# A kernel of eight fused transformer stages: the first attention's keys folded away, the second attention unrolled, the third's loads reordered, the last ranking in six groups

## The edit

First attention: the scores are taken as (xn Wq + bq) against (ctx Wk + bk) without making keys. Once, at the start, the product of Wq and the transpose of Wk ("mix") and two bias terms are made; then a slot computes xn mix, and scores against the raw context. The term of a row that the key's bias adds is summed by VectorE ("dot") and put into the offset of the exponential. Second attention: the loops are unrolled, the context has two buffers, ScalarE normalises x, VectorE makes the fold of x, and GpSimd only that of the context. Third attention: the wait for the scattered results of the experts moves from the end of their stage to behind the first weight loads of the next, and the mask's rows are made in three parts. Last stage: groups of batches (0, 4), (4, 8), (8, 10), (10, 12), (12, 14), (14, 16) for five before, and the scatter of batch 10 is put ahead of the inner barrier.

```diff
@@ -269,8 +273,9 @@
             def slot(b, u):
                 if live(b + 3):
 
-                    g.wait_ge(v_mm, b + 2)
-                    fr.root(g, b + 3, 1 - u)
+                    fr.rstd_of(g, b + 3, 1 - u)
+                    g.wait_ge(s_mm, b + 2)
+                    fr.context(g, b + 3, 1 - u)
             slots(g, slot)
...
@@ -278,9 +283,15 @@
             v.sem_inc(o_used, 2)
             fr.stats(v, 0, 0)
             fr.stats(v, 1, 1)
+            v.wait_ge(q_in, 64)
+            v.tensor_copy(bk_all[:], bk[:].unsqueeze(2).broadcast_to([P, C, P])).then_inc(bk_rdy, 1)
             fr.normalised(v, 0, 0)
             fr.normalised(v, 1, 1)
-            v.wait_ge(q_in, 32)
+            v.wait_ge(along_mm, 1)
+            v.tensor_scalar(along[:], bankC[0].rearrange("p c d -> p (c d)")[:, 0:D], scale, None, ALU.mult)
+            v.tensor_scalar(both[:], bankC[0][:, 1, 0:1], scale, None, ALU.mult)
+            v.tensor_scalar(far[:], bankC[0][:, 1, 1:1 + C], 1.0, None, ALU.mult).then_inc(along_rdy, 1)
+            v.wait_ge(along_rdy, 1)
 
             def add_up(b, u):
...
@@ -297,8 +308,12 @@
                 if live(n):
                     v.wait_ge(q_mm, n + 1)
                     for c in range(C):
-                        last = v.tensor_scalar(qT[:, nu, c], bankB[nu][:, c], bq[:, c:c + 1], scale, ALU.add, ALU.mult)
+                        last = v.tensor_scalar(qT[:, nu, c], bankB[nu][:, c], far[:, c:c + 1], scale, ALU.add, ALU.mult)
                     last.then_inc(q_rdy, 1)
+                    for c in range(C):
+                        last = v.scalar_tensor_tensor(xq[:, nu, c], fr.xn[:, nu, c], 1.0, along[:], ALU.mult, ALU.mult,
+                                                      accum_out=dot[:, nu, c:c + 1])
+                    last.then_inc(dot_rdy, 1)
                 if live(b):
                     v.wait_ge(p_rdy, b + 1)
...
@@ -317,22 +332,23 @@
                     fr.normalised(v, b + 3, nu)
                 if live(n):
                     v.wait_ge(s_mm, n + 1)
-                    v.tensor_reduce(nm[:, nu, :], bankB[nu], AX.X, ALU.max, negate=True).then_inc(nm_rdy, 1)
+                    v.tensor_reduce(top[:, nu], bankB[nu], AX.X, ALU.max).then_inc(nmx_rdy, 1)
+                    v.wait_ge(nmx_rdy, n + 1)
+
+                    v.scalar_tensor_tensor(off[:, nu], dot[:, nu], both[:], top[:, nu], ALU.add, ALU.add).then_inc(off_rdy, 1)
+                    v.wait_ge(off_rdy, n + 1)
+                    v.scalar_tensor_tensor(nm[:, nu], dot[:, nu], both[:], off[:, nu], ALU.add, ALU.subtract).then_inc(nm_rdy, 1)
             slots(v, slot)
             add_up(B - 1, (B - 1) % 2)
 
         @block.scalar
         def _(a):
+            a.wait_ge(mix_mm, 1)
+            a.activation(mix[:], bankC[1], ACT.Copy).then_inc(mix_rdy, 1)
             fr.turned(a, 0, 0)
...
@@ -348,20 +364,29 @@
 
         @block.tensor
         def _(pe):
+            pe.wait_ge(q_in, 64)
+            product(pe, lambda m: bankC[1][:, m], lambda k, m: wqT[:, k, chunk(m)], lambda k: wkT[:, k]).then_inc(mix_mm, 1)
+            for m in range(C):
+                for k in range(C):
+                    pe.matmul(bankC[0][:, 1, 1 + m:2 + m], wkT[:, k, chunk(m)], bq[:, k:k + 1], start=(k == 0), stop=(k == C - 1))
+            pe.wait_ge(bk_rdy, 1)
+            for k in range(C):
+                pe.matmul(bankC[0][:, 1, 0:1], bk_all[:, k], bq[:, k:k + 1], start=(k == 0), stop=(k == C - 1))
+            for k in range(C):
+                last = pe.matmul(bankC[0][:, 0], bk_all[:, k], wqT[:, k], start=(k == 0), stop=(k == C - 1))
+            last.then_inc(along_mm, 1)
             fr.turn(pe, 0, 0)
-            pe.wait_ge(q_in, 32)
+            pe.wait_ge(mix_rdy, 1)
 
             def slot(b, u):
                 n, nu = b + 1, 1 - u
                 if live(n):
...
+                        pe.wait_ge(w_in, 32)
                     pe.wait_ge(fr.cT_rdy, n + 1)
-                    product(pe, lambda m: bankC[nu][:, m], lambda k, m: wk[:, k, chunk(m)],
-                            lambda k: fr.cT[:, nu, k]).then_inc(k_mm, 1)
                     product(pe, lambda m: bankA[nu][:, m], lambda k, m: fr.cT[:, nu, k, chunk(m)],
                             lambda k: wv[:, k]).then_inc(v_mm, 1)
                 if live(b + 2):
@@ -373,9 +398,8 @@
                     transpose4(pe, bankC[u], pr[:, u], env.ident[:]).then_inc(pT_mm, 1)
                 if live(n):
                     pe.wait_ge(q_rdy, n + 1)
-                    pe.wait_ge(k_rdy, n + 1)
                     product(pe, lambda m: bankB[nu][:, m], lambda k, m: qT[:, nu, k, chunk(m)],
-                            lambda k: kT[:, nu, k]).then_inc(s_mm, 1)
+                            lambda k: fr.cT[:, nu, k]).then_inc(s_mm, 1)
                 if live(b):
                     pe.wait_ge(v_rdy, b + 1)
...
@@ -1288,17 +1314,17 @@
         def _(sp):
...
                 load_weight(sp, t[:], w[n], w_in)
+            sp.dma_start(ctx_in[:, 1], cv[1]).then_inc(c_in[1], 16)
             for t, n in ((inner, "inner"), (rot, "rot"), (own, "own")):
                 sp.dma_start(t[:], w[n]).then_inc(s_in, 16)
-            with sp.Fori(1, B) as b:
-
-                sp.wait_ge(cs_rdy, b)
-                sp.wait_ge(cw_mm, b)
-                sp.dma_start(ctx_in[:], cv[bass.ds(b, 1)].rearrange("b p c d -> p (b c) d")).then_inc(c_in, 16)
+            for b in range(2, B):
+                sp.wait_ge(cs_rdy, b - 1)
+                sp.wait_ge(cw_mm, b - 1)
+                sp.dma_start(ctx_in[:, b % 2], cv[b]).then_inc(c_in[b % 2], 16)
 
         @block.gpsimd
...
-
-                g.tensor_tensor(dst[:, 0], src[:, 0], src[:, 1], ALU.add)
-                return g.tensor_tensor(dst[:, 1], src[:, 0], src[:, 1], ALU.subtract)
-
-            def fold_x(b):
-                g.wait_ge(xn_rdy, b + 1)
-                if not (isinstance(b, int) and b == 0):
-                    g.wait_ge(fx_mm, b)
-                halves(xs, xn).then_inc(xs_rdy, 1)
+                if b >= 1:
+                    g.wait_ge(xn_rdy, b)
+                ln_rstd(g, ch, mv, rstd, env.mhalf, env.eps5).then_inc(root_rdy, 1)
+                g.wait_ge(root_rdy, b + 1)
+                for c in range(C):
+                    ins = g.tensor_scalar(shift[:, c:c + 1], mv[:, c, 0:1], rstd[:, c:c + 1], -1.0, ALU.mult, ALU.mult)
+                ins.then_inc(rstd_rdy, 1)
 
             def fold_c(b):
-                g.wait_ge(c_in, 16 * b + 16)
-                if not (isinstance(b, int) and b == 0):
+                g.wait_ge(c_in[b % 2], 16 * (b // 2) + 16)
+                if b >= 1:
                     g.wait_ge(fc_mm, b)
-                halves(cs, ctx_in).then_inc(cs_rdy, 1)
+                g.tensor_tensor(cs[:, 0], ctx_in[:, b % 2, 0], ctx_in[:, b % 2, 1], ALU.add)
+                g.tensor_tensor(cs[:, 1], ctx_in[:, b % 2, 0], ctx_in[:, b % 2, 1], ALU.subtract).then_inc(cs_rdy, 1)
 
             norm(0)
-            fold_x(0)
             fold_c(0)
             norm(1)
-            fold_x(1)
             fold_c(1)
 
             def body(b, one, two):
                 if two:
+                    fold_c(b + 2)
                     norm(b + 2)
-                    fold_x(b + 2)
-                    fold_c(b + 2)
             trailing(g, body)
 
...
@@ -1348,11 +1367,12 @@
             def stats(b):
                 ln_stats(v, ch, env.x[:, b], st, mv, env.scrap).then_inc(st_rdy, 1)
 
-            def apply(b):
-                v.wait_ge(rstd_rdy, b + 1)
-                if not (isinstance(b, int) and b == 0):
-                    v.wait_ge(xs_rdy, b)
-                ln_apply(v, xn, env.x[:, b], mv, rstd).then_inc(xn_rdy, 1)
+            def fold_x(b):
+                v.wait_ge(xn_rdy, b + 1)
+                if b >= 1:
+                    v.wait_ge(fx_mm, b)
+                v.tensor_tensor(xs[:, 0], xn[:, 0], xn[:, 1], ALU.add)
+                v.tensor_tensor(xs[:, 1], xn[:, 0], xn[:, 1], ALU.subtract).then_inc(xs_rdy, 1)
 
             def first(b):
...
@@ -1388,6 +1408,7 @@
                     ins = v.match_replace(rep[:, c], top[:, c], corr[:, c], BIG)
                 ch.link(ins)
                 if two:
+                    v.wait_ge(xn_rdy, b + 2)
                     stats(b + 2)
                 v.wait_ge(ex_rdy, b + 1)
                 for c in range(C):
...
@@ -1408,8 +1429,6 @@
                                           own[:].unsqueeze(2).broadcast_to([P, 8, KD]),
                                           mix[:, c].unsqueeze(1).broadcast_to([P, 8, KD]), ALU.mult)
                 ins.then_inc(blk_rdy, 1)
-                if two:
...
@@ -1421,6 +1440,8 @@
                 v.wait_ge(o_mm, b + 1)
                 v.scalar_tensor_tensor(env.x[:, b], bank(7), env.tg[:, 1:2], env.x[:, b], ALU.mult, ALU.add).then_inc(x_rdy, 1)
                 if two:
+                    fold_x(b + 2)
+                if two:
                     ch.end(EACH)
             trailing(v, body)
```

(90 more changed lines are left out.)

27 lines of the change are left out of this document (11 added, 16 removed).

## The computation

```python
x = x + tanh(g_xattn[0]) * L0_xattn(layernorm(x), ctx, Wq, bq, Wk, bk, Wv, bv)
x = x + tanh(g_ffn[0])   * L0_ffn(...)          # heads, experts
x = x + tanh(g_xattn[1]) * L1_xattn(layernorm(x), ctx, ctx, wq, wk, wv, wo)
x = x + tanh(g_ffn[1])   * L1_ffn(...)          # routed experts
x = x + tanh(g_xattn[2]) * L2_xattn(layernorm(x), ctx, mask, Wq, Wkv, Wproj, bproj)
x = x + tanh(g_ffn[2])   * L2_ffn(...)
x = x + tanh(g_xattn[3]) * L3_xattn(...)
x = x + tanh(g_ffn[3])   * L3_ffn(...)          # top 1 of 8 experts

def L0_xattn(q_in, k_v, Wq, bq, Wk, bk, Wv, bv):
    q, k, v = q_in @ Wq + bq, k_v @ Wk + bk, k_v @ Wv + bv
    return softmax(q @ k.T * scale) @ v

def L1_xattn(queries, keys, values, wq, wk, wv, wo):
    Q, K, V = heads(queries @ wq), heads(keys @ wk), heads(values @ wv)   # 16 heads of 16
    corr = irfft(rfft(Q) * conj(rfft(K)))       # over the 256 rows
    w = softmax(top_k(corr, 5))                 # per column
    return sum_i(w[i] * V rolled by idx[i] within its head) @ wo
```

## The kernel as it stood

| what | us |
|---|---|
| time, median of 3 (range) | 3088.42 (3076.74 to 3089.12) |
| the profiled execution, its span | 3081.97, 3080.2 |
| first attention, first load issued to the next stage's first | 30.62 to 193.86 |
| the same, 45 to 180 us: TensorE busy, VectorE, ScalarE, GpSimd | 135.00, 75.03, 42.22, 19.14 of 135 |
| second attention, first load to the next stage's | 1254.77 to 1503.03 |
| the same, 1275 to 1480 us: TensorE busy, VectorE, ScalarE, GpSimd | 182.67, 174.45, 99.97, 65.02 of 205 |
| last scatter of the routed experts issued; first instruction of the third attention | 1761.40; 1771.24 |
| third attention, to the next stage's first load | 1771.24 to 2210.50 |
| last stage, row scatters after its inner barrier (12 of them) | 2756.91 to 2776.87 |

### One profiled run, no edit

The page is one execution under the profiler, slowest core; times in us unless marked ns, Lnnn a source line. Parts: engine busy times, 40 slices in busy tenths (PEclk is TensorE's granted clock), DMA queues, the critical chain, the costliest instruction groups (busy, mean ns, idle before and its releaser), DMA issues. The chain is left out here.

```text
span 3080.2 us, 58324 instructions
## 1 busy us (share of the span) xinstructions
PE 2833.9 (92%) x20827; PEld 2264.9 (74%) x20828; DVE 1718.6 (56%) x4482; ACT 1223.4 (40%) x2343; POOL 620.7 (20%) x964
## 2 busy tenths in 40 slices
PE   7979999999999799888799879999799998978998
PEld 6866666666666688777688756666588887867998
DVE  4547777777776111588686567777422217861111
ACT  1325555555555121344344524454433324442221
POOL 1111111211111000233275511111000004551111
PEclk9989999999999899999899979999899999988999
DMA  3049900000000344100224420000211102025553
GB/s 121 0 158 393 393 10 0 0 0 0 0 0 1 123 152 154 43 20 17 71 74 134 125 71 21 20 20 7 64 55 55 47 9 76 15 88 179 183 179 122
DMA packets 126567, 246.48 MB, mean 80 GB/s; under 512 B 17132, under 2 KB 76780, under 8 KB 120048
## 3 DMA queue, kind: packets, MB, share of 16 engines
q1 hardware_dynamic: 116560, 219.59, 20.6%
q0 software_dynamic: 9888, 25.38, 2.3%
HBM read 149.01 MB, written 97.75 MB: 80 GB/s over the span
## 5 line engine op out<-in xcount | busy, mean ns | idle before, releaser
L513 DVE TENSOR_REDUCE m0hnm<-banks 128x4 f32<-128x1024 f32 x256 | 313.1, 1223 | 173.6 <-PE banks L441 173.5
L540 ACT ACTIVATE m0hpT<-banks 128x1024 f32<-128x1024 f32 x256 | 262.8, 1026 | 356.7 <-PE banks L454 356.7
L441 PE MATMUL banks<-m0hk,m0hq 32*128 32x256 f32 x2048 | 293.3, 404 | 12.1 <-DVE m0hnm L513 11.7
L454 PE MATMUL banks<-m0hq,m0hk 32*128 32x256 f32 x2048 | 292.4, 403 | 1.1 <-ACT m0hpT L540 1.1
L538 ACT ACTIVATE a2hpT<-banks,a2hlow 128x512 f32<-128x512 f32 x256 | 162.0, 684 | 191.1 <-PE banks L454 191.0
L441 PEld LDWEIGHTS banks<-m0hk,m0hq 32*128 32x128 f32 x2048 | 176.9, 186 | 64.5 <-DVE m0hnm L513 33.5
L513 DVE TENSOR_REDUCE a2hnm<-banks 128x4 f32<-128x1024 f32 x128 | 156.7, 1224 | 87.4 <-PE banks L441 87.4
L454 PEld LDWEIGHTS banks<-m0hq,m0hk 32*128 32x128 f32 x2048 | 178.6, 185 | 2.1 <-issue 1.7
L441 PE MATMUL banks<-a2hk,a2hq 32*128 32x256 f32 x1024 | 147.8, 407 | 24.8 <-DVE a2hnm L513 24.7
L3178 PEld LDWEIGHTS banks<-E3xT,E3w 128*128 128x128 f32 x1248 | 147.2, 194 | 1.9
L3178 PE MATMUL banks<-E3xT,E3w 128*128 128x128 f32 x1248 | 147.3, 277 | 0.0
(11 more groups left out here) (485 smaller groups left out, 6484.0 us busy)
## 6 DMA issues: line engine op xcount, KB each, us to landing
E3w<-in_L_ffn_W_dram SPq DMA_DIRECT2D x39, 1024.0 KB, 4.8
slots<-M0pad SPq DMA_DIRECT2D x8, 4290.0 KB, 34.8
slots_x<-M0pad SPq DMA_DIRECT2D x8, 4290.0 KB, 36.0
E0w<-in_L_ffn_fw_dram SPq DMA_DIRECT2D x64, 512.0 KB, 4.5
E2w<-in_L_ffn_w_dram SPq DMA_DIRECT2D x16, 1024.0 KB, 7.3
E1xin<-slots SPq DMA_DIRECT2D x71, 130.0 KB, 2.1
A2routed<-routed SPq DMA_DIRECT2D x16, 512.0 KB
wide_all<-in_L_ffn_W_dram SPq DMA_DIRECT2D x8, 1024.0 KB, 8.5
```

What stands on the lines that cost most here:

```text
L441: ins = pe.matmul(self.scores[:, j, tc], self.q[strip(half, j), u, e, c, chunk(tc)], self.k[strip(half, j), u, e, c], start=True, stop=True)
L454: ins = pe.matmul(self.turned[:, j, kc], self.k[strip(half, j), u2, e2, c2, chunk(kc)], self.q[strip(half, j), u2, e2, c2], start=True, st ...
L513: v.tensor_reduce(self.nm[:, e, :, at:at + 33:32].rearrange("p c g -> p g c"), self.scores, AX.X, ALU.max, negate=True).then_inc(self.nm_r ...
L540: ins = a.activation(dst, self.turned, ACT.Exp)
```

## Expected

The prediction took TensorE to bound the first attention and a ring through several engines the second; savings of 23 + 14 + 6 + 1 = 44 us gave 3044 us, range 3026 to 3064.

## Timing with the edit

New time over old: 0.985, so faster.

The changed kernel takes 3036.9 us, median of 4 runs (3035.5 to 3044.16), against 3086.35 us before in the same session; the ratio is 0.985, with a 95% interval from 0.9823 to 0.9877. Measured again with the last experiments it was 3037.97 us against 3082.2, a ratio of 0.9862 (0.9843 to 0.988). Ratios and intervals are taken over the fast runs, so they are not always the quotient of the two medians beside them, and one run of the kernel before, 3343.17 us at a granted clock of 0.842, is left out of them.

A forecast was written before the change was run, and what follows sets the result against it.

The forecast's parts named there:

- The step that mattered: First attention: TensorE has no gap, so dropping the 1.73 us key product from sixteen slots saves 27.7 us.
- VectorE's extra dot and offset hidden: First attention: VectorE's added passes and small steps, estimated at 1.5 us in a slot, stay hidden behind TensorE.
- The term for the head: First attention, ahead of the loop: the mix, its bias terms and their copies delay the first queries by some 4 us.
- GpSimd's fold of x beside VectorE's spectrum operations: Second attention: 256-column operations take 0.94 us beside GpSimd, 0.41 alone; without this fold the five take about 2.2 us.
- The reading of the gap: Second attention: TensorE was said to sit idle for 1.58 us before the correlation.
- the gain of a slot: Second attention: 0.9 us in each of sixteen slots, with the context's fold now meeting VectorE's earlier steps; 14 us less.
- Land behind the barrier and the loads, worth 2 us: Start of the third attention: scattered expert results land behind the barrier and the loads, saving 2 us.
- The mask block is split, with 4 us back: Third attention: splitting the 4.59 us mask block ahead of the first maxima gives 4 us back.
- the two scatters behind the barrier: Last stage: two scatters fewer behind its barrier save 2 us.
- The 1 us that the sixth group was to cost: Last stage: the extra group of batches costs about 1 us.
- the rival, VectorE as the new bound: Both attentions: VectorE becomes the bound, 1.7 us more in each of 32 slots, 3098 us; chance of slower 0.02.

## Review

### Why the total came out as forecast, and the parts did not

The main cause of the gain, with its number: TensorE bounds the first attention (busy for all of 135.00 us in the middle of the stage before), and taking the key product out of each of its sixteen slots cut a slot from 9.51 to 7.78 us. With that part of the change alone the stage took 139.5 us for 163.2, and the kernel was faster by a ratio of 0.9934. The second attention gave 17.4 us and the last stage 8.4 us; the third attention took 4.7 us back.

- First attention, forecast 23 us less. The step that mattered was right: 1.73 us in each slot, VectorE's extra dot and offset hidden (they take 1.25 us in a slot, estimated at 1.5), the loop bound by TensorE. The term for the head, some 4 us for which no row was given, was too small: from the first load to the first product of the loop it was 5.2 us before, and 11.5 to 12.2 us in four traces after, 14.2 to 14.3 in three, so the mix and bias terms cost 6 to 9 us. Against that, the loop and its end gave 30.0 us and not 27.7 (27.1 in the one trace with the slow start): before, the loop's own first products were slow (3.75 and 2.65 us for eight matmuls that later take 1.89), and now this slow stretch lies in the head. The stage gained 18.1 and 23.1 us in two traces of the whole change.
- Second attention, forecast 14 us less, measured 17.4. That GpSimd's fold of x beside VectorE's spectrum operations stretched them held, and without it the five took 2.16 us for 3.89 (the estimate was 2.2). The reading of the gap was off: TensorE's matmuls waited 1.21 us ahead of the correlation, and the 1.58 us of the forecast is the idle time of the weight loads. The mis-sized term is the gain of a slot, 0.9 us forecast and 1.34 measured: the fold of the context, which was expected to slow VectorE's earlier steps, slowed one operation of 0.42 us to 0.65. Over the slots this makes 19.4 us, of which the first correlation, 19.0 us behind the stage's first load for 17.1 before, gave 1.9 back. Putting only the fold of x back on GpSimd gave 241.7 us for 230.8, so 10.8 of the 17.4 us hang on it, but only 0.56 of the 1.34 us of a slot. The other 6.6 us, and 0.78 us of a slot, come from the rest of that part, on which the forecast put nothing: unrolled loops, a second context buffer, and the normalisation on ScalarE, which delays GpSimd's folds so that only two of the five operations meet them. These were not run apart.
- Third attention, forecast 6 us less together with the routed experts' end, measured 4.1 us more. This step failed, in both its halves. "Land behind the barrier and the loads, worth 2 us": from the last scatter to the next stage's first load it took 9.8 us with the wait and 9.8 us without it, so the wait was never what held the barrier; and the routed rows, now issued behind the mask loads and added by VectorE only after the mask has landed, were used 10.4 us behind the stage's first load for 3.8. "The mask block is split, with 4 us back": most of the block only moved, 3.00 us of it in front of the fifth maxima. With the routed rows first again and the split kept the stage took 436.9 us for 444.1, which sizes both: 7.0 us lost by the place of the rows, about 2 us won by the split. Neither half of that place was run alone, but the trace says what each would leave: the rows landed 10.4 us behind the first load, and VectorE's wait for the mask ended at 9.1 us with 0.95 us of mask work behind it, so undoing one of the two would still have left the rows unused until about 10 us. One other trace with this part lost less: 442.2 us for the third attention, and 0.2 us more than before with the routed experts, which took 265.5 us there.
- Last stage, forecast 1 us less, measured 8.4 less (6.5 in three other traces with this part). The mis-sized step was to count only the two scatters behind the barrier. With the five groups put back the stage took 537.3 us again. Followed through the traces of before and after, the gain has four pieces. Two scatters fewer stood ahead of the inner barrier too, and the first load behind the barrier came 3.0 to 3.3 us after the last of them was done in every trace, so it opened earlier: from the start of the last output product ahead of it to that load 7.6 us for 10.2. From that load to the end of the last scatter it was 21.2 us for 23.2, the 2 us of the forecast. The last scatters no longer went out behind the two weight loads of 1 MB each, and the loads of the rows came 3.0 us after the last one for 7.3; but from these to the first expert product it was 6.8 us for 4.1, so this piece is worth 1.6 us. The last 1.9 us lie ahead of the last output product (198.6 us from the stage's first load for 200.5; 199.7 and 199.8 in three other traces), and what made them stays open. The 1 us that the sixth group was to cost shows nowhere. That the weight loads cause the late landing is read from the order of the rows in all eight traces, and was not tried by itself.
- The sum, 44 us forecast, 49 us measured and 44 when measured again. The stages that were changed took 40.0 and 44.5 us less in the two traces of the whole change; what else tells the two traces apart lies in the unchanged stages, 1061.8 against 1055.6 us for the heads and experts of the first layer above all. The sum held by luck, because the misses cancel: 10 us too little time forecast for the third attention against 7 us too much for the last stage and 3 us for the second attention. That TensorE sets the pace in the first attention and VectorE stays off it in the second is what the forecast of "faster" rested on, and the rival, VectorE as the new bound, did not come: it cost no idle time on TensorE in the first, and in a slot of the second TensorE waits 0.46 us for it, where before it waited 0.41 us at the same place and 1.21 us ahead of the correlation.

### What to carry to other kernels

Where one engine has no gap, a whole operation taken from it is worth its start-to-start time, and what has to be checked is whether the engine that inherits the work stays hidden and what the preparation ahead of the loop costs (6 to 9 us here, of 30 won); where the bound is a ring through several engines, each waiting for the one before and the first for the last of the slot before, look for the other engine that runs beside its last link. Loads of a stage share one queue in this kernel: the load that opens the longest chain goes first, ahead of those that are needed later, and a wait on another load should not stand in front of its use in an engine's list. A wait that is moved past a barrier gives nothing unless the trace shows that the wait, and not the barrier, ended last.

### What the runs showed of the hardware that was not expected

- A load of the mask's columns, only 4 KB, took 6.6 us to land with 1.8 MB of loads issued in the 2.4 us ahead of it, and the routed rows of 512 KB issued 0.8 us behind it landed after 7.2 us (7.6 in the second trace of the whole change); issued first they were used after 3.7 to 4.1 us.
- Removing a wait for the landing of scatters ahead of a barrier left the time from the last scatter to the next stage's first instruction at 9.8 us. In the profile this stretch is idle with GpSimd's own queue named as its releaser, and what holds it stays open.
- Scatters issued by GpSimd after two weight loads of 1 MB each had gone out had landed, so that the loads of their rows could be issued, 7.0 to 7.3 us after the last one was done on GpSimd (three traces), and 3.0 to 3.4 us after it where the weight loads came behind the last scatters (five traces).
- The same first eight matmuls of the first attention took 3.75 us in one trace and 1.96 to 1.97 us in six others, with a granted clock of 1.00 for the 15 us around them in each; with it this stage differed by 2.9 us. How long the products ahead of them ran slow differed too, by 2.0 to 2.8 us.
